# A state-space block on one core: convolution, diagonals, biases, residual and tree walk change engines, and the softplus corrections go by chunks

## The chip, the core and the metric

One core of one Trainium2 chip runs the whole program. The metric is the time of one execution in device microseconds (us); lower is better. The kernel before has three runs. The profile is of one execution of it, and its times count from the first instruction.

The engines here are TensorE (PE, with its weight loads as PEld), VectorE (DVE), ScalarE (ACT), GpSimd (POOL) and SyncE (SP), which only issues DMAs. SBUF is the memory that they work in, PSUM the one that TensorE writes.

## What is computed

Sixteen sequences of 192 tokens (64 from image patches, 128 from a suffix match over text ids) and 192 channels go through one layer. Cut to what matters:

```
x   = layer_norm(layer_norm(h))
xh, z = x @ in_proj_w.T                      # 384 + 384 channels
for dr in (forward, backward):
    xc = silu(causal_conv1d(xh, 4 taps) + b)
    dt_r, B, C = xc @ x_proj_w.T             # 12, 16, 16
    dt = softplus(dt_r @ dt_proj_w.T + b)
    s[t] = exp(dt*A) * s[t-1] + (dt*xc) * B  # 384 x 16 states
    y  = sum_n s*C + xc*Dskip
m = out_proj((y_f + y_b) * silu(z)) + x
m = fc2(gelu(fc1(layer_norm(m)))) + fc2_b + m
h = h + m
v = layer_norm(h);  logits = v @ nodes_in.T   # 21 nodes
out = h + (tree walk of 11 levels: gelu(logit) of each node reached) @ nodes_out
```

## The kernel before

The sequences go in eight blocks of two (384 columns: 2 x 192). A block is 48 phases, numbered `q` from 0 to 47: 2 directions, 3 chunks of 128 channels, 8 pairs of states. The first 24 phases are the forward direction (dr 0). Each phase passes the same ring:

- ScalarE writes the decays `exp(dt*A)` for 768 elements, two ACTIVATE of 382 (`decays`, L528), four phases ahead.
- TensorE writes the scan's input to one of two pairs of PSUM banks (`fill`, L728): `diagB` is B spread on a diagonal (one 64x64 diagonal for each of 16 states, 3 parts), `dtuT` is dt*u turned to rows. The fill of phase q+1 waits for scan q-1.
- VectorE scans (`scan`, L903), 128x768, reading decay from SBUF and the input from PSUM.
- GpSimd multiplies by C (`product`, L383), 128x768, both operands in SBUF.
- TensorE adds the products up in PSUM (`reduce`, L742), three phases later.

All else is put between the rings of the phases, by tables that name the phase. On TensorE, `PRE_PE` and `POST_PE` name what is done at the end of iteration q, which is in this order: fill(q+1), reduce(q-3), pre, post. PRE uses are in PSUM bank 6 and prepare the next block (H0 to H2, Z0 to Z2: halves of the input projection; XP; DF and DB: the dt projection forward and backward; UF and UB: transposes of dt*u; BTF and BTB: of B; Y0 to Y2: folding of y). POST uses are in bank 7 and finish the block before (OUTP, NORM_T, FC1, FC2, FFF_T, LOGITS, COEF_T, FFF_OUT). A bank is given back by the engine that takes it (`pre_free`, `post_free`), and TensorE waits for that in its order. Every engine works strictly in its own order.

Of the work around the ring:

- Convolution: ScalarE writes for each chunk four products of a tap with the projected columns (`prods`, L441, 12 in a block), and GpSimd adds them (`conv`, L236 and L239, 18 adds of 128x384 in phases 17 to 29). In the prologue VectorE adds them.
- Diagonals: TensorE turns B, ScalarE copies it to `bt` (L456), GpSimd multiplies it with the mask (`diagonal`, L371, 6 of 128x1024 in a block, phases 13 to 15 and 42 to 44).
- Softplus (`soft`): ScalarE takes relu and abs from PSUM (L466, L467), then exp, 1+e and ln over 1152 columns (L510, L516, L517), and VectorE corrects the rounding in three steps of 1152 columns (L880, L883, L886) and multiplies dt by u in three of 384 (`dt_times_u`, L892). For the next block's forward direction ScalarE does it in phase 37 and VectorE in phases 39 to 41; for this block's backward direction in phases 6 and 8 to 10.
- Bias and rows: VectorE adds the fc2 bias (L962) and, after each of the two FC2 parts, the block's input `h` (L935).
- Walk of the tree: VectorE, 18 small instructions in phases 39 to 41 (`walk`, L975 to L999).

Of `USES`, each pair (block, use) has a running number that the semaphores count.

Of the kernel before, what the change touches and what calls it, by code (L numbers as in the profile page):

```python
# [1114 lines left out]
```

## Time and profile before

| | us |
|---|---|
| median of 3 runs | 1414.99 |
| lowest, highest | 1414.31, 1416.54 |
| the profiled execution, its own time | 1416.54 |
| its span from first to last instruction | 1414.7 |
| mean granted clock of TensorE | 0.884 of full |

The first scan begins at 112.8 us, the last at 1350.6 us. Blocks 1 to 6 are nearly equal, and block 4 (740.0 to 900.4 us) stands for them. Its phases 0, 8, 12, 17, 24, 32 and 41 start at 740.0, 761.5, 779.2, 791.5, 811.4, 844.0 and 874.2 us, and block 5 starts at 900.4 us. A row of a timeline gives start, length, engine, line, operation, what is written and read, and in brackets how long the engine had been idle before and for whom. Lengths of neighbours overlap a little; the distance between starts is what an instruction takes of its engine.

### The profile page before, as it was taken

To read this page: it belongs to the slowest core of one execution; us is meant where nothing else is said; L and a number is where in the kernel's file an instruction comes from. 1 tells how busy PE (TensorE), PEld (TensorE's weight loads), DVE (VectorE), ACT (ScalarE), POOL (GpSimd) and SP (SyncE) were. 2 spreads that over 40 slices of the span, in tenths; PEclk is the share of its full clock that TensorE was granted. 3 is DMA by queue.
4 is the path that set the end of the run, shared out by engine and by line. 5 is a ranking of instruction groups with operands and counts; after the bars stand their busy time and mean duration, and the time that the engine had idled before them with its cause. 6 is when DMAs were issued, how large, how long until landed. Compare 5 with 4: busy or idle time off the path is not lost.

```text
span 1414.7 us, 24057 instructions
## 1 busy us (share of the span) xinstructions
PE 1142.9 (81%) x9544; PEld 631.5 (45%) x9544; DVE 1037.8 (73%) x974; ACT 852.6 (60%) x1497; POOL 988.3 (70%) x675
## 2 busy tenths in 40 slices
PE   2428977998878977998878977999778978989874
PEld 2305434554445543554445534555444534555433
DVE  6237758787788788787788787786878787787921
ACT  0148656766837766666747667567757667567511
POOL 0545896879576985779666985869756885768620
PEclk9657989999989998999879998999979998899975
DMA  6040111102020201202020100202020110202000
GB/s 192 12 124 1 37 54 33 60 12 79 3 98 1 80 13 33 67 4 87 2 87 13 61 30 25 76 1 91 2 79 21 46 45 25 77 1 90 2 9 8
DMA packets 32185, 63.00 MB, mean 45 GB/s; under 512 B 6429, under 2 KB 14730, under 8 KB 31946
## 3 DMA queue, kind: packets, MB, share of 16 engines
q1 hardware_dynamic: 30794, 59.89, 13.0%
q0 software_dynamic: 1280, 1.58, 0.7%
q8 instruction: 75, 1.23, 0.4%
q14 instruction: 36, 0.29, 0.1%
HBM read 58.71 MB, written 2.75 MB: 43 GB/s over the span
## 4 chain that ended last, share of the span: by engine, by line
PE 46%; DVE 19%; issue 14%; ACT 12%; POOL 8%; DMA 1%; SPq 0%; DVEq 0%; POOLq 0%; ACTq 0%
PE ps L728 14%; PE ps L742 13%; DVE hring L903 5%; DVE dtu L892 4%; POOL hring L383 4%; PE ps L635 4%; PE ps L672 3%; PE ps L655 3%; DVE gl L883 2%; ACT decay L528 2%; PE ps L694 2%; PE ps L662 1%; POOL xc L239 1%; ACT dt L466 1%; PE ps L623 1%
## 5 line engine op out<-in xcount | busy, mean ns | idle before, releaser
L383 POOL TENSOR_TENSOR hring<-hring,crep 128x768 f32<-128x768 f32 x384 | 717.6, 1879 | 283.8 <-DVE hring L903 283.2
L903 DVE TENSOR_TENSOR_SCAN hring<-decay,ps 128x768 f32<-128x768 f32 x384 | 665.3, 1749 | 220.6 <-PE ps L728 216.1
L728 PE MATMUL ps<-diagB,dtuT 64*128 64x128 f32 x4608 | 410.7, 306 | 75.7 <-DVE hring L903 74.9
L528 ACT ACTIVATE decay<-dt,a_neg 128x382 f32<-128x382 f32 x768 | 416.6, 608 | 42.7 <-DVE hring L903 42.1
L728 PEld LDWEIGHTS ps<-diagB,dtuT 64*128 64x128 f32 x4608 | 331.0, 202 | 239.1 <-DVE hring L903 147.6
L742 PE MATMUL ps<-hring,ident 64*64 64x384 f32 x3072 | 356.2, 536 | 19.5 <-POOL hring L383 18.0
L742 PEld LDWEIGHTS ps<-hring,ident 64*64 64x64 f32 x3072 | 86.3, 138 | 78.6 <-issue 18.2
L541 ACT ACTIVATE yhalf<-ps 128x384 f32<-128x384 f32 x96 | 41.7, 486 | 116.9 <-PE ps L742 116.9
L371 POOL TENSOR_TENSOR diagB<-mask,bt 128x1024 f32<-128x1024 f32 x48 | 96.8, 2018 | 14.6 <-DVE dt L886 14.6
L635 PE MATMUL ps<-x1T,w_in 96*128 96x384 f32 x192 | 92.4, 568 | 6.9 <-ACT prods L441 4.4
L239 POOL TENSOR_TENSOR xc<-xc,prods 128x384 f32<-128x384 f32 x84 | 77.0, 926 | 0.0
L935 DVE TENSOR_TENSOR hh<-hh,h 128x384 f32<-128x384 f32 (+1 forms) x16 | 74.1, 4633 | 0.6
L655 PE MATMUL ps<-yhalf,mask 128*64 128x384 f32 x192 | 70.7, 499 | 1.1 <-ACT yhalf L541 1.1
L662 PE MATMUL ps<-ident,dtu 128*128 128x128 f32 x144 | 31.6, 338 | 41.0 <-DVE dtu L892 38.2
L892 DVE TENSOR_TENSOR dtu<-dt,xc 128x384 f32<-128x384 f32 x48 | 62.4, 1351 | 0.3
L635 PEld LDWEIGHTS ps<-x1T,w_in 96*128 96x128 f32 x192 | 30.7, 199 | 64.6 <-issue 53.7
L474 ACT ACTIVATE dtuT<-ps 128x384 f32<-128x384 f32 x48 | 23.5, 490 | 58.7 <-PE ps L662 58.7
L672 PE MATMUL ps<-w_out,yz 128*128 128x192 f32 (+1 forms) x192 | 38.2, 403 | 21.6 <-DVE hh L927 20.9
L644 PE MATMUL ps<-xdbl,w_dt 44*128 44x384 f32 x96 | 46.1, 562 | 8.7 <-ACT dtu L467 8.1
L662 PEld LDWEIGHTS ps<-ident,dtu 128*128 128x128 f32 x144 | 17.9, 164 | 77.3 <-issue 69.1
L502 ACT ACTIVATE xc<-xc 128x1152 f32<-128x1152 f32 x16 | 17.7, 1155 | 53.1 <-POOL xc L239 51.5
L528 ACT ACT_TABLE_LOAD x38 | 48.8, 1283 | 0.7
(122 smaller groups left out, 1094.2 us busy)
## 6 DMA issues: line engine op xcount, KB each, us to landing
crep<-c_rows SPq DMA_DIRECT2D x128, 384.0 KB, 3.4
decay<-in_x_pad SPq DMA_DIRECT2D x2, 1024.0 KB, 7.3
crep<-in_patches SPq DMA_DIRECT2D x1, 2048.0 KB, 9.6
out<-hh SPq DMA_DIRECT2D x16, 96.0 KB, 2.5
c_rows<-xdbl SPq DMA_DIRECT2D x64, 6.0 KB
out<-hh SPq DMA_DIRECT2D x16, 48.0 KB, 2.5
w_in<-in_w_in SPq DMA_DIRECT2D x1, 576.0 KB
w_fc<-in_w_fc SPq DMA_DIRECT2D x2, 288.0 KB
```

The lines of the kernel that those rows point to most:

```text
L239: ins = eng.tensor_tensor(dst, dst, moved, ALU.add)
L371: g.tensor_tensor(diagB[:, dr, p, :].rearrange("p (n t) -> p n t", t=SPAN), mask[:, :].rearrange("p (a t) -> p a t", a=1).broadcast_to([12 ...
L383: g.tensor_tensor(h, h, crep[:, i, :], ALU.mult).then_inc(S["prodd"], 1)
L528: ins = a(dst[:, :, n, 0:L - 1], src, ACT.Exp, scale=a_neg[:, dr, c, 2 * i + n:2 * i + n + 1])
L635: ins = mm(PRE, w_in[:, part, e * 128:(e + 1) * 128], x1T[:, part, :], start=(part == 0), stop=(part == 1))
L655: ins = mm(ps[part * 64:part * 64 + 64, 6, 0:COLS], mask[:, :], yhalf[:, y, part, :], start=(j == 0), stop=(j == 1), tile_position=(0, par ...
L672: ins = mm(ps[rows, 7, col:col + width], x[:, at:at + rows.stop - rows.start], w, start=(i == 0), stop=(i == len(terms) - 1), tile_positio ...
L728: ins = mm(bank[:, :, p, :], dtuT[rows, dr, p, c * 128:(c + 1) * 128], diagB[rows, dr, p, 2 * i * SPAN:(2 * i + 2) * SPAN], start=True, st ...
L742: ins = mm(ps[odd * 64:odd * 64 + 64, 4 + h, 0:COLS], lhs[rows, rows], rhs(odd)[rows], start=start, stop=stop, tile_position=(h * 64, odd ...
L892: ins = v.tensor_tensor(natural(dtu[:, c, :]), by_part(dt[:, dr, c, :]), by_part(xc[:, dr, c, :]), ALU.mult)
L903: v.tensor_tensor_scan(hring[:, Q % HRING, :][:, way], decay[:, Q % DECAYS, dr:dr + PHASE][:, way], filled[:, way], 0.0, ALU.mult, ALU.add ...
L935: v.tensor_tensor(x, x, h0[:, (kk * TILES + t) * DIM:(kk * TILES + t + n) * DIM] .rearrange("p (t d) -> p t d", d=DIM), ALU.add).then_inc( ...
```

## The change

The convolution moves to VectorE: `conv(kk, c, i)` reads the projected columns from PSUM, one tensor_scalar to `mid` and six scalar_tensor_tensor for each chunk (21 in a block of 384 columns). For this, `x1T` is padded by three zero columns on either side of a sequence and doubled, H is 396 columns wide and stays in PSUM until its seventh instruction is through. The twelve ACTIVATE of `prods` go. The diagonals move to VectorE and read B straight from PSUM; the ACTIVATE of `bt` goes. The bias is added to `h` and then `h` to the rows by GpSimd (`add_bias`, `add_rows`), two instructions of 128x576. The walk is done by GpSimd in 25 small instructions, with adds in place of the two reductions, in phases 41 to 43, from a copy of the logits that ScalarE makes. The softplus corrections and dt*u stay on VectorE, in 12 instructions of 384 columns for each direction, in nine slots. ScalarE has one ACTIVATE more for each softplus (-1). The next block's backward softplus is now prepared before that block starts, so the prologue has both directions of block 0. The transposes of dt*u go by chunk and not by part, and Y0, Y2 and the transposes of B go through bank 7. Tables of phases are new.

```diff
+CONV_AT = ({10: (0, 1, 2, 3), 11: (4, 5, 6)}, {15: (0, 1, 2, 3), 16: (4, 5, 6)}, {21: (0, 1, 2, 3), 22: (4, 5, 6)})
-SILU_AT = 30
-SOFT_B_AT, SOFT_F_AT = 6, 37
-SOFT_V = ({39: (0,), 40: (1,), 41: (2,)}, {8: (0,), 9: (1, 2)})
-DIAG_AT = ((42, 43, 44), (13, 14, 15))
+SILU_AT = 23
+SOFT_F_AT, SOFT_B_AT = 32, 45
+SOFT = (((0, 0),), ((0, 1), (1, 0)), ((0, 2),), ((0, 3), (1, 1)), ((1, 2),), ((1, 3), (2, 0)), ((2, 1),), ((2, 2),), ((2, 3),))
+SOFT_V_F_AT, SOFT_V_B_AT = 33, 46
+DIAG_AT = ({36: (0, 1), 37: (2,)}, {13: (0, 1), 14: (2,)})
-ROWS_AT, GELU_AT, WALK_AT = 7, 26, (39, 40, 41)
+ROWS_AT, BIAS_AT, RESID_AT, GELU_AT, WALK_AT = 7, 8, 17, 22, (41, 42, 43)
...
 @block.gpsimd
+            def add_rows(kk):
+                pool.wait_ge(S["res_b"], kk + 1)
+                at_least(pool, "m_ready", kk + 1)
+                x = hh[:, :, :].rearrange("p t d -> p (t d)")
+                g.tensor_tensor(x, x, h0[:, kk * TILES * DIM:(kk + 1) * TILES * DIM], ALU.add).then_inc(S["res_h"], 1)
...
 @block.scalar
+                a(one_e[:, :, :], dtu[:, :, :], ACT.Identity, bias=1.0).then_inc(S["soft_o"], 1)
+                a(gl[:, :, :], dtu[:, :, :], ACT.Ln, bias=1.0)
+                act.wait_ge(S["soft_o"], m + 1)
+                a(one_e[:, :, :], one_e[:, :, :], ACT.Identity, bias=-1.0).then_inc(S["soft_l"], 1)
...
                 elif u == LOGITS:
+                    at_least(act, "coef_ready", kk)
+                    a(logit[:, :, :].rearrange("p t n -> p (t n)"), POST[:, 0:TILES * NODES], ACT.Identity)
...
                 if i == DF[-1]:
                     soft(0, 0)
+            soft(0, 1)
...
 @block.vector
+            def diagonals(kk, dr, parts):
+                at_least(dve, "post_full", post_count(*((kk, BTB) if dr else (kk - 1, BTF))) + 1)
+                at_least(dve, "filled", PHASES * (kk - 1) + PHASES // 2 * (dr + 1))
+                for p in parts:
+                    ins = v.tensor_tensor(
...
+            def conv(kk, c, i):
+                n = (CONVS - 1) * (CH * kk + c)
+                x = padded(ps[:, 6, 0:PER * WIDE])
+                if i == 0:
+                    at_least(dve, "pre_full", pre_count(kk - 1, H[c]) + 1)
+                    ins = v.tensor_scalar(padded(mid[:, :]), x[:, :, MARGIN:MARGIN + L], taps[:, c, TAPS - 1:TAPS],
+                                          chan[:, 0, c:c + 1], ALU.mult, ALU.add)
...
+                for c, step in SOFT[q + 2] if q + 2 < len(SOFT) else ():
+                    soft(k, 1, c, step)
+                if k < BLOCKS - 1:
+                    if SOFT_V_F_AT <= q < SOFT_V_F_AT + len(SOFT):
+                        for c, step in SOFT[q - SOFT_V_F_AT]:
+                            soft(k + 1, 0, c, step)
+                    if q >= SOFT_V_B_AT:
+                        for c, step in SOFT[q - SOFT_V_B_AT]:
+                            soft(k + 1, 1, c, step)
```

On VectorE, the end of block 1 before, from the scan of phase 39 on (L903 are scans, L880, L883 and L886 the corrections, L892 dt*u, L912 the gate, the rest the walk):

```order
L903 SCALAR_TENSOR_TENSOR hring<-decay,ps 128x768 x9
L880 SCALAR_TENSOR_TENSOR diagB<-diagB,dtu 128x1152
L981 TENSOR_SCALAR go_r<-ps 128x63
L984 TENSOR_SCALAR go_l<-go_r 128x63
L985 TENSOR_TENSOR go_r<-go_r,act_l 128x63
L986 TENSOR_TENSOR go_l<-go_l,act_l 128x63
L987 COPY tree<-go_l 128x6
L988 COPY tree<-go_r 128x6
L903 SCALAR_TENSOR_TENSOR hring<-decay,ps 128x768
L912 TENSOR_TENSOR yz<-ps,gate 128x384
L883 TENSOR_TENSOR gl<-gl,diagB 128x1152
```

And now, from phase 33 on (L989 are scans, L934, L937, L940 the corrections, L944 dt*u, L953 the diagonals):

```order
L934 TENSOR_TENSOR one_e<-one_e,dtu 128x384
L989 SCALAR_TENSOR_TENSOR hring<-decay,ps 128x768
L937 TENSOR_TENSOR gl<-gl,one_e 128x384
L934 TENSOR_TENSOR one_e<-one_e,dtu 128x384
L989 SCALAR_TENSOR_TENSOR hring<-decay,ps 128x768
L940 TENSOR_TENSOR dt<-dt,gl 128x384
L989 SCALAR_TENSOR_TENSOR hring<-decay,ps 128x768
L944 TENSOR_TENSOR dtu<-dt,xc 128x2x3x64
L937 TENSOR_TENSOR gl<-gl,one_e 128x384
L953 TENSOR_TENSOR diagB<-mask,ps 128x1024 x2
L989 SCALAR_TENSOR_TENSOR hring<-decay,ps 128x768
```

The walk has left VectorE, the corrections begin six phases earlier and lie between many scans, and the diagonals have come among them.

On GpSimd, the middle of block 1 before (L383 are products, L236 and L239 adds of the convolution, L361 to L363 a layer norm's powers):

```order
L383 TENSOR_TENSOR hring<-hring,crep 128x768
L236 TENSOR_TENSOR xc<-prods 128x384 x2
L383 TENSOR_TENSOR hring<-hring,crep 128x768
L239 TENSOR_TENSOR xc<-xc,prods 128x384
L383 TENSOR_TENSOR hring<-hring,crep 128x768
L239 TENSOR_TENSOR xc<-xc,prods 128x384 x2
```

And now, phases 41 to 44 (L435 are products, the rest the walk's three parts; the third has 13 instructions, the first three of which are shown):

```order
L398 TENSOR_SCALAR go_r<-logit 128x63
L399 TENSOR_TENSOR go_r<-go_r,act_l 128x63
L400 TENSOR_SCALAR go_l<-go_r 128x63
L401 TENSOR_TENSOR go_l<-go_l,act_l 128x63
L392 TENSOR_TENSOR tree<-tree,go_l 128x6
L392 TENSOR_TENSOR tree<-tree,go_r 128x6
L435 TENSOR_TENSOR hring<-hring,crep 128x768
L392 TENSOR_TENSOR tree<-tree,go_l 128x6x2
```

GpSimd has no convolution in phases 17 to 29 any more, and between products 40 and 43 it now has the walk.

## Rows read from the trace of the kernel before

**Rows 1.** The page, part 1: TensorE's busy time, share and instructions.

```profile
PE 1142.9 (81%) x9544; PEld 631.5 (45%) x9544; DVE 1037.8 (73%) x974; ACT 852.6 (60%) x1497; POOL 988.3 (70%) x675
```

**Rows 2.** Stretches of block 4: length, each engine's busy time, granted clock, DMA.

```profile
739.90:761.40 21.50, 20.64 (x192) 10.99 (x193) 16.30 (x17) 15.45 (x27) 16.28 (x13) 1.00 0.13 34
761.40:779.00 17.60, 14.71 (x113) 8.86 (x112) 15.92 (x12) 10.31 (x20) 10.20 (x5) 0.90 0.00 1
779.00:791.80 12.80, 12.80 (x136) 7.07 (x133) 11.44 (x15) 8.53 (x18) 10.47 (x8) 1.00 0.00 1
791.80:811.40 19.60, 19.42 (x178) 10.37 (x174) 12.00 (x8) 14.85 (x31) 19.60 (x15) 1.00 0.26 86
811.40:844.00 32.60, 23.27 (x202) 12.64 (x198) 27.40 (x21) 21.31 (x32) 28.38 (x25) 0.90 0.14 47
844.00:874.50 30.50, 27.55 (x247) 14.81 (x247) 23.42 (x26) 25.74 (x43) 18.04 (x10) 0.93 0.04 13
874.50:900.40 25.90, 20.42 (x142) 11.21 (x146) 20.17 (x20) 10.20 (x20) 18.90 (x10) 0.68 0.27 94
```

**Rows 3.** Timeline of TensorE in phases 20 and 21 of block 4.

```profile
804.70 0.94 PE L728 MATMUL ps<-diagB,dtuT 64*128 64x128 f32 x12
805.57 0.88 PE L742 MATMUL ps<-hring,ident 64*64 64x384 f32 x8
806.37 1.56 PE L694 MATMUL ps<-pT,w_fc 96*128 96x384 f32 x4
...
809.53 0.91 PE L635 MATMUL ps<-x1T,w_in 96*128 96x384 f32 x2
```

**Rows 4.** Timeline of VectorE in phase 29 of block 4.

```profile
827.34 9.73 DVE L935 TENSOR_TENSOR hh<-hh,h 128x384 f32<-128x384 f32 x1
```

**Rows 5.** Timeline of GpSimd at that time.

```profile
827.77 0.94 POOL L239 TENSOR_TENSOR xc<-xc,prods 128x384 f32<-128x384 f32 x1
...
834.85 1.81 POOL L383 TENSOR_TENSOR hring<-hring,crep 128x768 f32<-128x768 f32 x1
```

**Rows 6.** Timeline of TensorE right after it.

```profile
838.79 1.65 PE L728 MATMUL ps<-diagB,dtuT 64*128 64x128 f32 x12 [6.86 <-DVE hring L903]
840.37 1.56 PE L742 MATMUL ps<-hring,ident 64*64 64x384 f32 x8
```

**Rows 7.** Timeline of ScalarE in phases 38 and 39, the forward softplus.

```profile
858.52 1.16 ACT L510 ACTIVATE dtu<-dtu 128x1152 f32<-128x1152 f32 x1
...
862.18 1.16 ACT L517 ACTIVATE gl<-dtu 128x1152 f32<-128x1152 f32 x1
```

**Rows 8.** Timeline of VectorE in phases 39 to 41.

```profile
863.38 2.62 DVE L880 SCALAR_TENSOR_TENSOR diagB<-diagB,dtu 128x1152 f32<-128x1152 f32 x1 [0.48 <-ACT gl L517]
...
870.18 0.53 DVE L912 TENSOR_TENSOR yz<-ps,gate 128x384 f32<-128x384 f32 x1
870.63 2.74 DVE L883 TENSOR_TENSOR gl<-gl,diagB 128x1152 f32<-128x1152 f32 x1
...
877.23 4.69 DVE L892 TENSOR_TENSOR dtu<-dt,xc 128x384 f32<-128x384 f32 x3
```

**Rows 9.** Groups of instructions by line: count, busy and mean ns, idle before.

```profile
L655 PE MATMUL ps<-yhalf,mask 128*64 128x384 f32 x192 | 70.7, 499 | 1.1 <-ACT yhalf L541 1.1
...
L363 POOL TENSOR_TENSOR pnb<-prs,pnegm 128x3 f32<-128x3 f32 x16 | 3.1, 193 | 1.3
```

**Rows 10.** Timeline of VectorE in the prologue.

```profile
96.60 1.36 DVE L880 SCALAR_TENSOR_TENSOR diagB<-diagB,dtu 128x1152 f32<-128x1152 f32 x1 [20.18 <-ACT gl L517]
...
105.61 4.47 DVE L854 TENSOR_SCALAR h<-h,flag 128x192 f32<-128x192 f32 x12
112.75 1.75 DVE L903 TENSOR_TENSOR_SCAN hring<-decay,ps 128x768 f32<-128x768 f32 x1 [2.67 <-ACT decay L528]
```

**Rows 11.** Timeline of VectorE at the end: first and last of 18 walk instructions.

```profile
1402.41 0.22 DVE L981 TENSOR_SCALAR go_r<-ps 128x63 f32<-128x63 f32 x1 [8.80 <-ACT act_l L564]
...
1405.54 0.17 DVE L999 SCALAR_TENSOR_TENSOR tree<-act_l,tree 128x3 f32<-128x3 f32 x1
```

More of the change, by code:

```diff
@@ new lines @@
+PRE_TAKE = {2: Z0, 4: Z1, 5: UB[0], 6: X1[0], 7: UB[1], 8: X1[1], 13: UB[2], 19: Z2, 27: XP, 29: DF[0], 30: DF[1],
+            31: DF[2], 38: UF[0], 39: DB[0], 40: UF[1], 41: DB[1], 43: UF[2], 44: DB[2]}
+NEXT = (*X1, *H, XP, *DF, UF[0], DB[0], UF[1], DB[1], UF[2], DB[2])
+NEXT = tuple(sorted(NEXT))
+USES = [(-1, i) for i in NEXT] + [(k, i) for k in range(BLOCKS) for i in range(Y1 + 1)
+                                  if k < BLOCKS - 1 or i not in NEXT]
+Y2, OUTP, BTB, NORM_T, FC1, FC2, FFF_T, LOGITS, BTF, Y0, COEF_T, FFF_OUT = \
+    0, (1, 2), 3, (4, 5), (6, 7, 8), (9, 10), (11, 12), 13, 14, 15, 16, (17, 18)
@@ new lines @@
+POST_TAKE = {10: OUTP[0], 11: OUTP[1], 16: NORM_T[0], 17: NORM_T[1], 19: FC1[0], 20: FC1[1], 21: FC1[2], 26: FC2[0],
+             27: FC2[1], 32: FFF_T[0], 33: FFF_T[1], 34: LOGITS, 45: COEF_T, 46: FFF_OUT[0], 47: FFF_OUT[1]}
+POSTS = [(-1, BTF)] + [(k, i) for k in range(BLOCKS + 1) for i in range(FFF_OUT[1] + 1)
+                       if (k if i == Y2 or i in BEHIND else k < BLOCKS - (i == BTF))]
+BY_ACT = (*NORM_T, *FC1, *FFF_T, LOGITS, COEF_T)
+def parts_of(i):
+    return 2 if i in (*Z, *H, Y1) else CH if i == XP else 1
@@ L625, in turn, with fold @@
                 return ins
+            def fold(bank, k, c, part):
+                at_least(pe, "y_taken", UNITS * k + CH + c + 1)
+                for j, y in enumerate((c, CH)):
+                    ins = mm(ps[part * 64:part * 64 + 64, bank, 0:COLS], mask[:, :], yhalf[:, y, part, :],
+                             start=(j == 0), stop=(j == 1), tile_position=(0, part * 64))
+                return ins
             def pre(k, i, part):
@@ new lines, in _ @@
+                if q == Y_AT[2] and k:
+                    gate_y(k - 1, 2)
+                if q in Y_AT[:2]:
+                    gate_y(k, Y_AT.index(q))
+                if q in DIAG_AT[1]:
+                    diagonals(k, 1, DIAG_AT[1][q])
+                if k < BLOCKS - 1:
+                    if q == LN_AT[0]:
+                        stats(k + 1)
+                    for c in range(CH):
+                        for i in CONV_AT[c].get(q, ()):
+                            conv(k + 1, c, i)
+                    if q in DIAG_AT[0]:
+                        diagonals(k + 1, 0, DIAG_AT[0][q])
@@ L1041, in _ @@
+                if k:
+                    if POST_TAKE.get(q) in (*OUTP, *FC2, *FFF_OUT):
+                        post(k - 1, POST_TAKE[q])
+                    for which, at in enumerate((NORM0_AT, NORM1_AT)):
+                        if q == at[0]:
+                            post_stats(k - 1, which)
             last = BLOCKS - 1
@@ L1049, in _ @@
             post_stats(last, 1)
-            for part in range(3):
-                walk(last, part)
             post(last, FFF_OUT[0])
```

525 lines of the change are left out of this document (240 added, 285 removed).

## Prediction, before the result was known

> **What bounds the kernel now.** I read the page's busy shares first, then the stretches of one block, then the timelines where the stretches are long. TensorE is the busiest engine at 81% [rows 1], but no engine is busy throughout, so the question is which one sets the pace in which stretch. [rows 2] give that for block 4. In phases 17 to 23 TensorE is busy for 19.42 of 19.60 us at the full clock. [rows 3] show why: at that clock a fill takes 0.87 us of the engine (distance of two starts) and a reduce 0.80, so 1.67 in each phase, two matmuls of a projection take 0.85 and the four of a first-layer chunk 1.49. GpSimd is just as busy there (19.60) with the adds of the convolution, but the phases come at TensorE's distances. So taking the adds from GpSimd shortens nothing in these phases.
>
> In phases 24 to 31 the length is 32.60 and TensorE is busy for only 23.27. Here the add of `h` to the rows stands: 9.73 us for 384 columns [rows 4], while GpSimd goes on through its queue until 836.66 [rows 5]; VectorE goes on only then, and TensorE waits 6.86 us and comes back at half the clock, with 1.65 for a fill [rows 6]. Phases 39 to 41 wait for softplus and walk. In both, VectorE is what the others wait for.
>
> **The unit prices.** A scan takes 1.67 of VectorE (two neighbours in the profile begin that far apart). A two-input operation from PSUM with 384 columns lasts 0.53 and lets the next begin after 0.45 [rows 8]; I take 0.47. A correction of 1152 columns lasts 1.36 with GpSimd idle [rows 10], so one of 384 is a third and a little: 0.47 too. But beside a product they wait: 2.74 and 2.62 for the same 1152 columns, and three of dt*u take 4.69 [rows 8] where three free ones are 1.4. From these I take that the second correction in a slot waits for the product that was released meanwhile: 1.65 more. A diagonal of 1024 columns lies between 0.47 and 1.36: 1.15. GpSimd's smallest instruction lasts 0.19 [rows 9]; with its semaphore 0.28.
>
> **The change, stretch by stretch**, for a block in the middle. Where VectorE leads I add its instructions, where TensorE leads its matmuls.
>
> Phases 0 to 7, now 21.5. Eight scans 13.4, nine corrections or dt*u 4.2, two slots with a second one 3.3, stats 1.9, a gate 0.5: 23.3. Phases 4 and 5 each have a half fold of y on TensorE (four matmuls, 1.43; their mean 0.499 is in [rows 9]) and need 3.55 rather than 2.2: 2.6. Sum 25.9, **4.4 longer**.
>
> Phases 8 to 11, now 17.7. They lose the whole-block corrections and dt*u. Left are four scans, seven instructions of convolution 3.5, two adds 0.9, and some 2.3 in which TensorE's output projection leads: 13.4, **4.3 shorter**.
>
> Phases 12 to 16, now 12.3: five scans 8.4, statistics 1.9, three diagonals 3.45, seven of convolution 3.5: 17.2, **4.9 longer**. TensorE leads there today, busy for all of 12.80 [rows 2]; under 17 its work is no longer the limit.
>
> Phases 17 to 23, now 19.9: TensorE has 7 x 1.67, three chunks of FC1 4.5, three projections 2.5 and 0.8 for the skip, and a little less: 20.2, **as now**. It hides the convolution's last 3.5.
>
> Phases 24 to 31, now 32.6: the wait of 9.73 and its echo are gone. TensorE's work at full clock is 22.6; it waits some 1.7 for silu, which comes behind gelu and two table loads. 24.3, **8.3 shorter**. This is the gain of the change.
>
> Phases 32 to 40, now 30.2: nine scans 15.0, eleven corrections 5.2, three second ones 5.0, three diagonals 3.45: 28.6. To this comes a **new wait**. ScalarE's softplus from exp to ln took 4.8 (858.52 to 863.34, [rows 7]); the added ACTIVATE makes it 6.0, and VectorE asks for it one phase after ScalarE's place in the tables, where it was two. I get the start of exp 0.6 us after scan 32 has begun and its end 5.0 after scan 33 is done. Behind this, LOGITS on TensorE waits for a copy that ScalarE makes after its softplus, and the clock falls as in [rows 6]: 1.9. Two half folds of y add 1.7. 37.2, **7.0 longer**. The walk's part in this stretch is out.
>
> Phases 41 to 47, now 26.2: seven scans 11.7, four corrections with one second 3.5, gates and final adds 1.9, together 17.1. The walk is now on GpSimd between products: 25 x 0.28 is 7.0. Its result comes 13 us after scan 41 has begun; COEF_T stands in iteration 44 of TensorE, and behind it the fill for phase 46, so scan 46 is 2.9 late. The backward softplus follows COEF's copy on ScalarE and VectorE waits 3.9 for it; gates and the last folds wait 2.4. 26.3, **as now**.
>
> The sum: +4.4 -4.3 +4.9 +0.3 -8.3 +7.0 +0.1 = **+4.1 for a block** (164.5 against 160.4), +24.6 for blocks 1 to 6. Block 0 has no work of the block before; What is then missing I price at 24: the folds of Y2 2.6, output projection and its adds 3.2, two sets of statistics 3.8, FC1 4.5, FC2 and its adds 5, the walk's lateness 2.9, last adds and waits 2. So 140 against 144.9 now: -5. Block 7 prepares nothing and has neither softplus wait: -6.
>
> **Prologue.** The first scan begins at 112.75 [rows 10]. Convolution by one bank in turn with TensorE costs 1.4, B's transposes 0.5, the added ACTIVATE 1.2; then after the first softplus ScalarE and TensorE alternate three times over a transpose and a dt projection (4 us each where three transposes took 4.5 in all), and a second softplus of 7.3 with its table loads follows before any decay, while the text mask (4.47 today, 2.9 unhindered) comes after it. First scan at 126: **+13.5**. **End.** The walk took 3.3 (1402.41 to 1405.71, [rows 11]) and will take 7; an add is saved: **+3**.
>
> Total 24.6 - 5 - 6 + 13.5 + 3 = +30. The profiled execution took 1416.54, which is 1.55 above the median of the runs; 1414.99 + 30 gives **1445**.
>
> **Rule and row.** The chip's port between VectorE and GpSimd shows in [rows 4, 5]: a VectorE instruction with two SBUF inputs that was ready at 827.34 did not run after the GpSimd instruction then running, but after seven more, when the queue was empty. The Trainium skill (SBUF — State Buffer, "SBUF: two separate sides") calls it an exclusive lock, given to whichever starts first, while the other blocks for the whole instruction. By that rule a wait is at most one product, 1.8; by the row it lasts as long as GpSimd has work in hand. My sum has one product for each, as GpSimd has little in hand in the slots; were it the row's way everywhere, the second rival's price holds.
>
> The Trainium skill (VectorE: DVE Perf Modes, "The TRN2 errata") gives a VectorE instruction a fixed 120 cycles from PSUM and 58 from SBUF; an estimate from it is 0.53 for each of 21 steps of convolution in place of the 0.47 of the trace, 1.2 in a block, and the sum would be 1453.
>
> **Rivals.** First, *faster*: ScalarE is ready in time. It may run four phases ahead and loses twelve ACTIVATE in a block, against two won. If softplus ends before VectorE asks, the waits of 5.0 and 3.9 go in seven blocks, -62: 1383. The point from which it decides is half: if both waits together are under some 4.5 a block, the change is no loss. For it speaks that ScalarE is busy for only 60% [rows 1]; against it that exp cannot start before the last dt projection of phase 31 and that in [rows 7, 8] VectorE came late by 0.48 even with a distance of two phases. 0.17, and with half of it at 1414.
>
> Second, *slower still*: corrections wait for GpSimd's queue as in [rows 4], or the clock stays low, since TensorE has only 1.67 of work in phases of 4.3. Each of the twelve single corrections of a block waiting one product more, half the time, is 0.9 x 12 x 7 = 76; a third of that gives 1470. 0.17.
>
> Third, *no change*: VectorE's work does not add as I say, since a late phase is made up where TensorE led; the loss of 4.1 a block and half the prologue fall away: 1416. 0.08.
>
> **The numbers.** Forecast 1445 with 0.58. Range 1400 to 1475: its ends are three quarters of the first rival's price (45 of 62) and the second rival with some room. About 0.1 lies outside on either side. 0.2% is 2.8 us, about what a measurement of this kernel can tell from no change. Faster 0.20 (the first rival and part of the third), same 0.07, slower 0.73.
>
> **What will show it.** The first scan near 126. Blocks of 164 between first scans, and in them phases 24 to 31 at 24 and 32 to 40 at 37. Idle time of VectorE before its first correction, put down to ScalarE, near 5 and 4 us a block. TensorE waiting for GpSimd's tree at COEF_T. Chunk corrections of 0.5 and of 2.2 in about equal shares of singles and seconds. I am wrong if the blocks are under 160, which the softplus waits alone could bring about, or if the convolution's steps last more than 0.6.

## The result, and the profile after

| | us |
|---|---|
| before, on the same chips (4 runs) | 1415.26 (1414.31 to 1416.54) |
| after (4 runs) | 1442.76 (1442.04 to 1444.93) |
| ratio | 1.0196, 95% interval 1.0179 to 1.0214 |
| span of the profiled execution | 1440.2 (before 1414.7) |
| mean granted clock of TensorE in it | 0.876 (before 0.884; the other three runs of the changed kernel had 0.878 to 0.886) |

The changed kernel is 27.5 us slower; 1445 was forecast. The page's first part, to be read beside [rows 1]:

```profile
PE 1163.3 (81%) x9544; PEld 640.4 (44%) x9544; DVE 1060.8 (74%) x1102; ACT 824.6 (57%) x1409; POOL 849.2 (59%) x717
```

VectorE has 128 instructions and 23 us more, GpSimd 139 us less. What GpSimd's relief is worth by itself no run shows. The stretches of block 4 show where the time is now. They answer to [rows 2]: the same phases, the same columns (length, busy time of PE, PEld, DVE, ACT, POOL, then granted clock, DMA share, GB/s).

```profile
759.60:784.10 24.50, 22.01 (x183) 10.70 (x183) 22.95 (x27) 11.45 (x24) 15.79 (x12) 0.93 0.09 28
784.10:797.80 13.70, 13.31 (x123) 8.29 (x127) 11.41 (x14) 8.22 (x18) 9.99 (x6) 1.00 0.01 1
797.80:815.30 17.50, 13.89 (x140) 7.73 (x136) 17.29 (x25) 8.71 (x17) 10.17 (x9) 0.97 0.01 2
815.30:836.20 20.90, 19.84 (x156) 9.85 (x156) 15.72 (x16) 11.31 (x19) 12.57 (x8) 0.95 0.34 116
836.20:861.00 24.80, 22.43 (x198) 13.44 (x202) 16.34 (x20) 18.87 (x32) 15.34 (x11) 0.93 0.11 33
861.00:897.40 36.40, 26.82 (x225) 16.22 (x223) 28.58 (x23) 25.32 (x41) 18.28 (x11) 0.77 0.00 1
897.40:923.40 26.00, 23.61 (x182) 11.98 (x180) 17.39 (x16) 19.00 (x30) 20.31 (x33) 0.87 0.30 107
```

Phases 24 to 31, which were 32.60 us, are 24.80: the 9.73 us add of [rows 4] is gone. Phases 8 to 11 are 3.9 shorter. Against that, phases 0 to 7, 12 to 16, 17 to 23 and 32 to 40 are longer by 3.0, 4.7, 1.3 and 5.9. In phases 12 to 16 VectorE is busy for 17.29 of 17.50 where TensorE was busy throughout before: the engine that leads has changed. In phases 32 to 40 no engine is busy throughout, and the clock is at 0.77. The timeline of VectorE shows two causes there (L934, L937, L940 are corrections, L944 dt*u, L953 diagonals, L989 scans; a slot is what stands between two scans):

```profile
869.36 0.56 DVE L934 TENSOR_TENSOR one_e<-one_e,dtu 128x384 f32<-128x384 f32 x1 [4.49 <-ACT one_e L553]
...
871.50 0.54 DVE L937 TENSOR_TENSOR gl<-gl,one_e 128x384 f32<-128x384 f32 x1
871.95 2.17 DVE L934 TENSOR_TENSOR one_e<-one_e,dtu 128x384 f32<-128x384 f32 x1
```

The first correction waits 4.49 us for ScalarE's softplus, whose last ACTIVATE is the one that the change added (L553). The second correction of a slot lasts 2.17 where the first lasts 0.54. TensorE in the same microseconds:

```profile
872.18 2.46 PE L714 MATMUL ps<-w_fin,pT 96*128 96x21 f32 x16 [6.17 <-ACT pT L596]
874.57 1.65 PE L780 MATMUL ps<-diagB,dtuT 64*128 64x128 f32 x12
...
893.12 0.88 PE L794 MATMUL ps<-hring,ident 64*64 64x384 f32 x8
893.93 0.55 PE L704 MATMUL ps<-ident,dtu 128*128 128x128 f32 x3
894.41 1.50 PE L671 MATMUL ps<-yhalf,mask 128*64 128x384 f32 x4
...
910.13 0.80 PE L760 MATMUL ps<-ident,tree 128*21 128x128 f32 x3 [2.17 <-POOL tree L410]
910.86 1.65 PE L780 MATMUL ps<-diagB,dtuT 64*128 64x128 f32 x12
```

LOGITS (L714) waits 6.17 us for ScalarE's copy of the transposed rows, which is queued behind the softplus, and the fill after it takes 1.65, nearly twice the 0.87 of [rows 3]: it runs at 1.2 GHz, the lower of the two clock levels, and not at 2.4 (granted 0.50 from 871.9 to 876.3). COEF_T (L760) waits 2.17 for the walk, now on GpSimd, and again the next fill is at half clock. Behind it VectorE's next softplus wait:

```profile
912.56 1.75 DVE L989 TENSOR_TENSOR_SCAN hring<-decay,ps 128x768 f32<-128x768 f32 x1 [3.61 <-PE ps L780]
917.26 0.56 DVE L934 TENSOR_TENSOR one_e<-one_e,dtu 128x384 f32<-128x384 f32 x1 [2.94 <-ACT one_e L553]
```

By line, over the whole execution, the groups of VectorE (count, busy time, mean ns, idle time before them):

```profile
L934 DVE TENSOR_TENSOR one_e<-one_e,dtu 128x384 f32<-128x384 f32 x48 | 73.4, 1529 | 81.3 <-ACT one_e L553 81.3
L953 DVE TENSOR_TENSOR diagB<-mask,ps 128x1024 f32<-128x1024 f32 x48 | 56.4, 1202 | 8.8 <-PE ps L735 8.8
L978 DVE SCALAR_TENSOR_TENSOR xc<-ps,taps,xc 128x384 f32<-128x384 f32 x96 | 53.8, 604 | 0.0
L937 DVE TENSOR_TENSOR gl<-gl,one_e 128x384 f32<-128x384 f32 x48 | 50.1, 1044 | 0.1
...
L1033 DVE TENSOR_SCALAR pnegm<-pmv 128x3 f32<-128x3 f32 x16 | 11.4, 712 | 0.5
```

And the prologue of VectorE, to be read beside [rows 10]:

```profile
75.44 0.68 DVE L967 TENSOR_SCALAR mid<-ps,taps,chan 128x384 f32<-128x384 f32 x1 [3.10 <-PE ps L687]
...
102.48 0.56 DVE L934 TENSOR_TENSOR one_e<-one_e,dtu 128x384 f32<-128x384 f32 x1 [10.82 <-ACT one_e L553]
...
125.25 0.56 DVE L934 TENSOR_TENSOR one_e<-one_e,dtu 128x384 f32<-128x384 f32 x1 [16.20 <-ACT one_e L553]
...
129.66 1.75 DVE L989 TENSOR_TENSOR_SCAN hring<-decay,ps 128x768 f32<-128x768 f32 x1
```

The first correction comes 5.9 us later than before (96.60), and the first scan 27.2 after it instead of 16.2, with a second softplus between them; moving that one (below) took 7.6 of these 11.0 away.

### The profile page after: what moved, and what is told of

The parts are those of the page before. It is cut to its first block, busy times and chain, and to the rows that moved or that the text cites. A ratio compares the mean times of both kernels' runs of the same rounds, so it can differ in the third digit from the quotient of the medians.

```text
span 1440.2 us, 24176 instructions
## 1 busy us (share of the span) xinstructions
PE 1163.3 (81%) x9544; PEld 640.4 (44%) x9544; DVE 1060.8 (74%) x1102; ACT 824.6 (57%) x1409; POOL 849.2 (59%) x717
## 4 chain that ended last, share of the span: by engine, by line
PE 47%; DVE 20%; ACT 14%; issue 11%; POOL 6%; DMA 1%; SPq 0%; DVEq 0%; POOLq 0%; ACTq 0%
PE ps L780 13%; PE ps L794 13%; DVE hring L989 9%; PE ps L714 5%; ACT decay L564 3%; POOL hring L435 3%; PE ps L671 3%; PE ps L746 3%; DVE diagB L953 2%; PE ps L687 2%; DVE xc L978 2%; PE ps L683 2%; PE ps L696 2%; PE ps L692 1%; DVE gl L937 1%
## 5 line engine op out<-in xcount | busy, mean ns | idle before, releaser
L435 POOL TENSOR_TENSOR hring<-hring,crep 128x768 f32<-128x768 f32 x384 | 715.1, 1873 | 458.3 <-DVE hring L989 453.3
L989 DVE TENSOR_TENSOR_SCAN hring<-decay,ps 128x768 f32<-128x768 f32 x384 | 665.5, 1746 | 160.2 <-PE ps L780 158.9
L794 PE MATMUL ps<-hring,ident 64*64 64x384 f32 x3072 | 361.3, 543 | 0.8 <-ACT yhalf L578 0.5
L934 DVE TENSOR_TENSOR one_e<-one_e,dtu 128x384 f32<-128x384 f32 x48 | 73.4, 1529 | 81.3 <-ACT one_e L553 81.3
L794 PEld LDWEIGHTS ps<-hring,ident 64*64 64x64 f32 x3072 | 86.8, 139 | 59.3 <-issue 19.5
L1019 DVE TENSOR_TENSOR hh<-ps,hh 128x384 f32<-128x384 f32 (+1 forms) x48 | 21.7, 452 | 68.2 <-PE ps L714 44.7
L500 ACT ACTIVATE dt<-ps,chan 128x384 f32<-128x384 f32 x48 | 27.8, 580 | 65.0 <-PE ps L696 65.0
L953 DVE TENSOR_TENSOR diagB<-mask,ps 128x1024 f32<-128x1024 f32 x48 | 56.4, 1202 | 8.8 <-PE ps L735 8.8
L683 PE MATMUL ps<-x1T,w_in 96*128 96x384 f32 x96 | 52.6, 634 | 3.5 <-DVE yz L998 3.5
L687 PE MATMUL ps<-x1T,w_in 96*128 96x396 f32 x96 | 48.2, 593 | 8.9 <-DVE xc L978 8.1
L978 DVE SCALAR_TENSOR_TENSOR xc<-ps,taps,xc 128x384 f32<-128x384 f32 x96 | 53.8, 604 | 0.0
L937 DVE TENSOR_TENSOR gl<-gl,one_e 128x384 f32<-128x384 f32 x48 | 50.1, 1044 | 0.1
L714 PE MATMUL ps<-w_fin,pT 96*64 96x21 f32 (+1 forms) x128 | 18.6, 321 | 37.6 <-ACT pT L596 37.6
L671 PEld LDWEIGHTS ps<-yhalf,mask 128*64 128x64 f32 x192 | 23.6, 146 | 43.5 <-issue 43.2
```

Of the source, the lines that this page charges most:

```text
L435: g.tensor_tensor(h, h, crep[:, i, :], ALU.mult).then_inc(S["prodd"], 1)
L671: ins = mm(ps[part * 64:part * 64 + 64, bank, 0:COLS], mask[:, :], yhalf[:, y, part, :], start=(j == 0), stop=(j == 1), tile_position=(0, ...
L683: ins = mm(PRE, w_in[:, part, e * 128:(e + 1) * 128], padded(x1T[:, k % 2, part, :])[:, :, MARGIN:MARGIN + L], start=(part == 0), stop=(pa ...
L687: ins = mm(ps[:, 6, 0:PER * WIDE], w_in[:, part, c * 128:(c + 1) * 128], x1T[:, (k + 1) % 2, part, :], start=(part == 0), stop=(part == 1))
L714: ins = mm(ps[rows, 7, col:col + width], x[:, at:at + rows.stop - rows.start], w, start=(i == 0), stop=(i == len(terms) - 1), tile_positio ...
L794: ins = mm(ps[odd * 64:odd * 64 + 64, 4 + h, 0:COLS], lhs[rows, rows], rhs(odd)[rows], start=start, stop=stop, tile_position=(h * 64, odd ...
```

## The experiments

All were compared with the kernel before on the same chip, whose median stayed between 1415 and 1417. The changed kernel did not run beside them, so distances from its 1442.76 are good to some 2 us, as that kernel's median moved by 1.5. The stretches given are means of blocks 1 to 6.

**The fourth ACTIVATE of softplus taken back.** VectorE subtracts the 1 itself.

```diff
-                a(gl[:, :, :], dtu[:, :, :], ACT.Ln, bias=1.0)
                 act.wait_ge(S["soft_o"], m + 1)
-                a(one_e[:, :, :], one_e[:, :, :], ACT.Identity, bias=-1.0).then_inc(S["soft_l"], 1)
+                a(gl[:, :, :], dtu[:, :, :], ACT.Ln, bias=1.0).then_inc(S["soft_l"], 1)
...
-                    v.tensor_tensor(w, w, e, ALU.subtract).then_inc(S["soft_v"], 1)
+                    v.scalar_tensor_tensor(w, w, -1.0, e, ALU.add, ALU.subtract).then_inc(S["soft_v"], 1)
```

> The changed kernel without the third ScalarE step of each softplus; VectorE's first correction takes the -1 in as a scalar_tensor_tensor of the same 384 columns. Theory (VectorE waits for ScalarE's softplus at phases 33 and 46, 4.5 and 2.9 us a block): each of the 14 waits inside blocks gets 1.15 shorter and the prologue 2.3: 1443 - 16 - 2 = 1425. Rival (the waits only take the place of another limit, TensorE or a bank): within 4 us of 1443.

(Its "third step" is the one called the fourth here: exp, +1, ln, -1.)

Measured: 1423.12 us, ratio 1.0061 (1.0034 to 1.0089), 20 us less than the changed kernel; its six runs lie between 1418.8 and 1431.3. The wait before the first forward correction went from 4.49 to 3.44. But phases 32 to 40 stayed at 36.6: in blocks 2 to 6 the gain was lost in that same stretch. TensorE in the experiment, at the place of L794 at 893.12 above, and then VectorE:

```profile
881.90 1.56 PE L793 MATMUL ps<-hring,ident 64*64 64x384 f32 x8
883.39 0.90 PE L703 MATMUL ps<-ident,dtu 128*128 128x128 f32 x3
884.22 2.00 PE L670 MATMUL ps<-yhalf,mask 128*64 128x384 f32 x4
```

```profile
887.13 1.75 DVE L988 TENSOR_TENSOR_SCAN hring<-decay,ps 128x768 f32<-128x768 f32 x1 [1.21 <-PE ps L779]
```

The two stretches of TensorE in the same columns as above, first the experiment's, then the changed kernel's:

```profile
881.90:886.15 4.25, 4.25 (x17) 1.46 (x16) 4.02 (x4) 2.37 (x5) 2.64 (x2) 0.61 0.01 2
893.10:895.80 2.70, 2.70 (x16) 0.98 (x15) 2.70 (x4) 2.55 (x6) 0.79 (x1) 1.00 0.00 0
```

The same reduce, transposes and fold took 0.88, 0.55 and 1.50 in the changed kernel, all at the full clock. Here the reduce, the transposes and the beginning of the fold still ran at the half (granted 0.61 over the three), and scan 41 came 1.21 late. The gain of the whole came from elsewhere: the first scan went from 129.7 to 128.0, block 0 from 142.6 to 135.5, and blocks 1 to 6 together from 978.4 to 968.2. Of these 10.2 us, 8.6 fall at COEF_T: from scan 45 to scan 46 it takes 2.76 in the mean instead of 4.20, since GpSimd's walk starts 0.4 after the late scan 41 and not 1.7, so that in block 4 COEF_T waits for nothing and the next fill runs at the full clock. This 8.6 is the least sure part: from block to block that distance is 2.2 or 5.4 in the experiment and 2.6, 3.3 or 5.4 in the changed kernel.

**Only bias and rows to GpSimd**, on the kernel before: `add_bias` and `add_rows` as in the change, here in phases 10 and 16, all else as it was.

```diff
+                if k and q == BIAS_AT:
+                    add_bias(k - 1)
+                if k and q == RESID_AT:
+                    add_rows(k - 1)
...
-                    v.tensor_tensor(x, x, h0[:, (kk * TILES + t) * DIM:(kk * TILES + t + n) * DIM]
-                                    .rearrange("p (t d) -> p t d", d=DIM), ALU.add).then_inc(S["h1_sum"], 1)
```

> The kernel before with one part of the change alone: GpSimd adds the fc2 bias to the block's input in phase 10 and that to the rows in phase 16, VectorE's two adds of h (L935) and the bias (L962) are out. Theory (the 9.7 us add that waited for GpSimd's queue is what phases 24 to 31 lose): these phases fall from 32.6 to about 25 us and the total by 7 x 8 and some more for the bias: 1350. Rival (the wait for the port moves with the add, GpSimd being full in phases 17 to 29): 1400 or more.

Measured: 1400.26 us, ratio 0.9894 (0.9878 to 0.9911). It gains 15 and not 65. Phases 24 to 31 fell only from 32.4 to 29.3, and phases 32 to 40 rose from 30.5 to 32.6. The timeline of VectorE tells why (L972 is the negated mean, a tensor_scalar of three elements):

```profile
827.37 5.32 DVE L972 TENSOR_SCALAR pnegm<-pmv 128x3 f32<-128x3 f32 x1
832.60 5.25 DVE L923 TENSOR_TENSOR_SCAN hring<-decay,ps 128x768 f32<-128x768 f32 x3
```

GpSimd at the same time:

```profile
826.49 1.80 POOL L397 TENSOR_TENSOR hring<-hring,crep 128x768 f32<-128x768 f32 x1
828.26 0.86 POOL L240 TENSOR_TENSOR xc<-xc,prods 128x384 f32<-128x384 f32 x1
829.09 3.57 POOL L397 TENSOR_TENSOR hring<-hring,crep 128x768 f32<-128x768 f32 x2
```

The stall was inherited by the next instruction that needs SBUF in this way, however small: it waited for the product running at 827.37 and for three more instructions, until nothing was left in GpSimd's queue that could run, at 832.66.

**Bias, rows and the negated mean to GpSimd**, on the kernel before: one more line moves. It serves both norms of a block, so both negated means move, and not only the second that the expectation names.

```diff
+                g.tensor_scalar(pnegm[:, :], pmv[:, 0, :], -1.0, None, ALU.mult)
...
-                dve.wait_ge(S["post_v"], base + 2)
-                v.tensor_scalar(pnegm[:, :], pmv[:, 0, :], -1.0, None, ALU.mult).then_inc(S["post_stats"], 1)
```

> The kernel before with bias and rows on GpSimd as in the third kernel of the first four, and with the negated mean of the second norm (three elements, a tensor_scalar of VectorE that waited 5.3 us in GpSimd's queue in that run) made by GpSimd too. Theory A, formed from that run: silu on ScalarE waits 7.8 us for GpSimd's last convolution add, and the decays stand behind it, so without VectorE's wait the scans wait for ScalarE: not over 1.5 us a block, 1400 - 8 = 1392. Theory B (the wait for the port is the whole loss): 5 us a block, 1365.

Measured: **1370.82 us**, ratio 0.9680 (0.9664 to 0.9696), the fastest version, faster than both kernels. Phases 24 to 31 fell from 29.3 to 24.4, and the scan follows the statistics at once:

```profile
812.83 0.22 DVE L970 BATCH_NORM_AGGREGATE pmv<-pst 128x2 f32<-128x6 f32 x2
812.96 3.37 DVE L924 TENSOR_TENSOR_SCAN hring<-decay,ps 128x768 f32<-128x768 f32 x2
```

So 16 instructions of three elements were worth 29 us. The gain in phases 24 to 31 can be had without the rest of the change, if this line moves too, which the change left on VectorE. Theory A is refuted by the sum, but the wait that it names is there: phases 32 to 40 rose to 33.8, 3.2 more than in the kernel before, since ScalarE's silu waits for GpSimd's last convolution add and TensorE for silu. The timelines of ScalarE and TensorE:

```profile
814.79 2.22 ACT L523 ACTIVATE xc<-xc 128x1152 f32<-128x1152 f32 x2 [7.76 <-POOL xc L240]
```

```profile
817.15 0.85 PE L661 MATMUL ps<-xc,w_x 128*44 128x384 f32 x4 [2.29 <-ACT xc L523]
```

**The product nearly taken away**, on the changed kernel: GpSimd multiplies 8 of the 768 columns and leaves the rest out.

```diff
-                g.tensor_tensor(h, h, crep[:, i, :], ALU.mult).then_inc(S["prodd"], 1)
+                g.tensor_tensor(h[:, 0:8], h[:, 0:8], crep[:, i, 0:8], ALU.mult).then_inc(S["prodd"], 1)
```

> The changed kernel, in which GpSimd multiplies 8 of the 768 columns of each phase by C and leaves the other 760 as the scan wrote them (so most of this multiplication is left out; every wait stays). Theory: the second correction of a slot takes 2.17 us because it waits for the product that the scan before it released, so with the product nearly gone it takes 0.55, as a single one does; the statistics' three-element subtraction falls from some 0.8 to under 0.3. Six such seconds in a block are on the path (two in phases 0 to 7, three in 32 to 40, one in 41 to 47), 6 x 1.6 x 7 blocks is 67 us, so some 1375 us, if VectorE still leads afterwards. Rival: the second correction is long for another reason (its order behind a scan, the semaphore of the first): it stays at 2.1 and the time falls by under 15 us, to 1428 or more.

Measured, in a single run: 1366.47 us, 76 less. The groups of VectorE, beside those of the changed kernel:

```profile
L953 DVE TENSOR_TENSOR diagB<-mask,ps 128x1024 f32<-128x1024 f32 x48 | 56.5, 1205 | 8.6 <-PE ps L735 8.6
L978 DVE SCALAR_TENSOR_TENSOR xc<-ps,taps,xc 128x384 f32<-128x384 f32 x96 | 53.8, 605 | 0.0
...
L934 DVE TENSOR_TENSOR one_e<-one_e,dtu 128x384 f32<-128x384 f32 x48 | 26.7, 557 | 84.5 <-ACT one_e L553 84.5
L937 DVE TENSOR_TENSOR gl<-gl,one_e 128x384 f32<-128x384 f32 x48 | 25.9, 539 | 0.1
...
L1033 DVE TENSOR_SCALAR pnegm<-pmv 128x3 f32<-128x3 f32 x16 | 2.7, 170 | 0.6
```

Corrections fall from 1529 and 1044 ns to 557 and 539, and the subtraction of three elements from 712 to 170. Diagonals and convolution, which take one operand from PSUM, keep 1205 and 605. The long seconds are waits for the product beside them. This is an upper bound of their price, since the walk's and the reduces' wait for products went too: phases 32 to 40 fell by 3.7, 41 to 47 by 3.5, 0 to 7 by 2.8, while 17 to 23 rose by 1.2.

**The diagonals back to GpSimd**, on the changed kernel, with ScalarE's copy `bt` and one for each phase, one or two phases later.

```diff
+                if q in DIAG_AT[1]:
+                    diagonal(k, 1, DIAG_AT[1].index(q))
+                if q in DIAG_AT[0] and k < BLOCKS - 1:
+                    diagonal(k + 1, 0, DIAG_AT[0].index(q))
...
-                        diagonals(k + 1, 0, DIAG_AT[0][q])
```

> The changed kernel with the diagonals back on GpSimd (phases 14 to 16 and 37 to 39, from a copy of B that ScalarE makes), all else as changed. Theory (VectorE leads in phases 12 to 16 and 32 to 40, so three diagonals of 1.15 are 3.45 in each): 15 sets, some 0.8 of each given back where TensorE takes the lead: 1443 - 15 x 2.7 = 1403. Rival (GpSimd's 1.9 for each makes VectorE's two-input corrections wait for the port longer): 1425 or more.

Measured: 1384.51 us, ratio 0.9774 (0.9758 to 0.9791): 58 less than the changed kernel, where 40 had been expected, and faster than the kernel before. Phases 12 to 16 fell by 3.4, 32 to 40 by 3.6 (granted clock 0.85 in block 4, against 0.77), 17 to 23 by 1.0, 24 to 31 by 1.1, but 41 to 47 rose by 2.1. So nearly the whole 3.45 of each set comes back, and block 0 fell by 8.6. The timelines of GpSimd and then TensorE name the rise:

```profile
864.11 0.39 POOL L410 TENSOR_SCALAR go_r<-logit 128x63 f32<-128x63 f32 x1
```

```profile
874.75 0.80 PE L790 MATMUL ps<-ident,tree 128*21 128x128 f32 x3 [4.85 <-POOL tree L422]
```

Scan 41 begins at 860.28 there and the walk 3.8 later (1.7 in the changed kernel: 897.42 and 899.14), since GpSimd is behind by its diagonals. COEF_T then waits 4.85 where it waited 2.17.

**The walk back to VectorE**, on the changed kernel, in the same phases.

```diff
@@ gpsimd
-                    if q in WALK_AT:
-                        walk(k - 1, WALK_AT.index(q))
@@ vector
+                    if q in WALK_AT:
+                        walk(k - 1, WALK_AT.index(q))
```

> The changed kernel with the tree walk back on VectorE, in the same phases 41 to 43, all else as changed. Theory (COEF_T holds TensorE up for the walk, and the backward softplus follows it on ScalarE): the walk's result comes some 3 us sooner, phases 41 to 47 fall from 26.0 to 24, the end gets 3.5 shorter: 1443 - 14 - 3 = 1426. Rival (VectorE is the limit there and 3.6 us of walk add to it): 1455.

Measured: 1450.83 us, ratio 1.0237 (1.0199 to 1.0276). That is 8 more than the changed kernel, but the four runs lie between 1444.2 and 1455.2 and the interval meets that of the changed kernel (1.0179 to 1.0214): that it is slower is not shown, but the gain of 17 that the theory gave is excluded. Two of the walk's small instructions wait for a product:

```profile
913.63 1.76 DVE L995 TENSOR_TENSOR tree<-tree,go_l 128x24 f32<-128x24 f32 x1
...
917.67 1.81 DVE L1014 TENSOR_TENSOR tree<-tree,tsum 128x3 f32<-128x3 f32 x1
```

COEF_T starts 13.65 us after scan 41 (906.83 to 920.48), against 12.71 with GpSimd's 25 instructions (897.42 to 910.13). The theory, that on VectorE the walk's result comes 3 us sooner, falls: its two waits take 3.2. In the profiled run phases 41 to 47 are longer (26.7 against 25.4) and 0 to 7 too (25.2 against 24.1). Only the end gained, 3.7.

**Convolution steps 3 to 6 cut to one column per sequence** in blocks 1 to 7 (the rest of these columns is left out).

```diff
-                    ins = v.scalar_tensor_tensor(dst, x[:, :, at:at + L], taps[:, c, TAPS - 1 - s:TAPS - s],
-                                                 padded(mid[:, :]) if s == 1 else dst, ALU.mult, ALU.add)
+                    n0 = 1 if kk and i > 2 else L
+                    ins = v.scalar_tensor_tensor(dst[:, :, 0:n0], x[:, :, at:at + n0], taps[:, c, TAPS - 1 - s:TAPS - s],
+                                                 (padded(mid[:, :]) if s == 1 else dst)[:, :, 0:n0], ALU.mult, ALU.add)
```

> The changed kernel, with steps 3 to 6 of each convolution chunk cut to one column in blocks 1 to 7 (leaves that part of the convolution out). Twelve steps of 0.53 become about 0.1. Theory (VectorE leads in phases 10, 11, 15 and 16, TensorE in 20 and 21): 8 x 0.45 = 3.6 a block are saved, less some 1 where TensorE takes over, and little of the third chunk: 1443 - 7 x 2.6 = 1425. Rival (all convolution is hidden by TensorE): 1443. Rival (nothing of it is hidden): 1443 - 7 x 5.2 = 1407.

Measured: 1415.41 us, ratio 1.0003 (0.9987 to 1.0018), 27 less. Phases 8 to 11 and 12 to 16 fell by 1.3 and 1.6, for four steps each. Phases 24 to 31 rose by 1.1, and block 0, in which block 1 is prepared, fell by 7.0. Phases 17 to 23 fell by 1.9 as well, where I had the steps hidden behind TensorE; the row of block 4 answers to the one that begins at 815.30 above:

```profile
794.90:814.00 19.10, 19.10 (x168) 10.30 (x168) 14.11 (x16) 10.73 (x19) 13.79 (x8) 1.00 0.38 124
```

TensorE is busy throughout at the full clock; with the steps the clock is at 0.95, TensorE waits, and it takes 0.74 more for what by the program is the same work (the trace has 156 and 168 records of it).

**The second softplus of the prologue moved behind the first decays**, on the changed kernel; its corrections move to the phases of block 0.

```diff
-            soft(0, 1)
             act.wait_ge(S["zeros_set"], 1)
...
+            soft(0, 1)
```

> The changed kernel with one thing moved: in the prologue ScalarE writes the first four decays before block 0's backward softplus, and VectorE's corrections for it start in phase 2 of block 0. Theory (the second softplus in the prologue is 7 us of the 16.9 by which the first scan is later): first scan at 121 to 122, and 3 of that lost again in phase 2, where VectorE waits for softplus: 1443 - 5 = 1438. Rival (TensorE and ScalarE in turn over transposes and projections are the whole delay, the softplus is hidden): no change.

Measured: 1442.16 us, ratio 1.0192 (1.0170 to 1.0214), no measurable change against the changed kernel. The first scan came 7.6 us sooner, and block 0 took 5.9 longer. VectorE:

```profile
122.09 3.40 DVE L989 TENSOR_TENSOR_SCAN hring<-decay,ps 128x768 f32<-128x768 f32 x2 [8.77 <-ACT decay L564]
...
130.80 1.33 DVE L934 TENSOR_TENSOR one_e<-one_e,dtu 128x384 f32<-128x384 f32 x1 [1.53 <-ACT one_e L553]
...
138.92 1.75 DVE L989 TENSOR_TENSOR_SCAN hring<-decay,ps 128x768 f32<-128x768 f32 x1 [2.60 <-PE ps L780]
```

The softplus is ScalarE's work either way; put after the first decays, it makes VectorE wait inside block 0. A sooner first scan is no gain by itself.

**Three of these together**: diagonals on GpSimd, no fourth ACTIVATE, second softplus late.

```diff
+                    diagonal(k, 1, DIAG_AT[1].index(q))
...
-                a(one_e[:, :, :], one_e[:, :, :], ACT.Identity, bias=-1.0).then_inc(S["soft_l"], 1)
...
-            soft(0, 1)
             act.wait_ge(S["zeros_set"], 1)
...
+            soft(0, 1)
```

> The changed kernel with three parts altered: diagonals on GpSimd, no third ScalarE step in softplus, block 0's backward softplus after the first decays. Theory (the three work at different places, so their gains add): 1443 - 40 - 19 - 5 = 1379, which would be faster than both kernels. Rival (they share a limit): 1395 or more.

Measured: 1378.35 us, ratio 0.9737 (0.9721 to 0.9753). The gains of the parts (58, 20 and 1) do not add up: it is 64 below the changed kernel, not 79. Blocks 1 to 6 together are 934.9 against 935.4 with the diagonals alone, where the fourth ACTIVATE alone had taken off 10.2. Its 8.6 at COEF_T is what does not come again: from scan 45 to scan 46 it is 8.05 in both, with COEF_T waiting 4.84 and 4.85 for GpSimd's walk. The other 5 are missing in the prologue with block 0 (5.7 gained where 8.9 and 1.7 were), which no run takes apart.

## Why the prediction was right, and where it missed

Direction and size came out: 1442.8 measured, 1445 forecast, and slower for most of the reasons given. The terms, as differences of the spans in us:

| term | forecast | measured |
|---|---|---|
| first scan | +13.5 | +16.9 |
| block 0 | -5 | -2.3 |
| blocks 1 to 6 | +24.6 | +15.0 |
| block 7 | -6 | -7.6 |
| from the last scan to the end | +3 | +3.6 |
| sum | +30 | +25.5 |

The sum is nearer than its terms. They miss by 3.4, 2.7, -9.6, -1.6 and 0.6, and these largely cancel; that 1445 lies within 3 us of the result is in part luck.

The stretches, means of blocks 1 to 6, forecast and measured: 25.9 and 24.1; 13.4 and 13.7; 17.2 and 17.5; 20.2 and 21.0; 24.3 and 24.9; 37.2 and 36.6; 26.3 and 25.4.

- **The gain in phases 24 to 31** was right in size (24.3 against 24.9), and for its reason: with the rows alone on GpSimd the stall moved on to the negated mean, and only with that gone too was the stretch 24.4. The changed kernel got there in another way: GpSimd has no convolution queued in these phases, so there is nothing to wait for.
- **Phases 12 to 16** were right by their addition on VectorE: with the diagonals on GpSimd the stretch fell by 3.4, and 3.45 was their price.
- **Phases 32 to 40**: softplus late, 5.0 forecast and 4.49 measured in block 4; LOGITS behind it and the half clock, as forecast. Second corrections were priced at 0.47 + 1.65 and took 2.17. Taking away the product shows that the cause is the one given.
- **Mis-sized: phases 0 to 7.** The forecast added 2.6 for phases in which TensorE's folds lead; VectorE's busy time is 22.95 of 24.50 there, so the excess was 1.55. This and the last stretch (backward softplus wait 3.9 forecast, 2.94 measured) came out 1.8 and 0.9 a block below the forecast and phases 32 to 40 another 0.6, 20 us in six blocks; the other stretches came out longer and give 11 back, which leaves the 8.6 us by which the six blocks together are under 6 x 164.5. Another 1.0 is that block 4 was 0.2 below the mean of the blocks before.
- **Mis-sized: the convolution step**, 0.47 forecast. The starts of L978 lie 0.53 apart (792.77 and 793.30), and it lasts 604 ns in the mean. "More than 0.6" was named as a sign of being wrong: it came, by 4 ns, and the small price was indeed wrong. The Trainium skill (VectorE: DVE Perf Modes, "The TRN2 errata"), from whose fixed cycles I had 0.53 as an estimate, was the better guide for this one step; the trace agrees. Its sum of 1453 was further off than 1445, since other terms erred the other way.
- **Failed: "It hides the convolution's last 3.5"** in phases 17 to 23. Shortening the steps there gave 1.9. TensorE's work alone is 19.1; with VectorE's bursts between the scans it waits, and its clock is at 0.95 and not 1.00. The terms written for this stretch also add up to 19.5 and not to 20.2, so the 21.0 measured is 1.5 above them.
- **Mis-sized: the prologue.** Up to the first correction I had 1.4 + 0.5 + 1.2 = 3.1, and it took 5.9. A chunk of convolution recurs each 7.05 us instead of 5.11, as each waits 3.10 for a projection that shares its bank: 3.9 for two distances, of which an earlier start gives back 2.0; the last chunk has 1.0 more of steps, from it to ScalarE's copy of XP 1.8 more pass, and the ACTIVATE is 1.2. From there to the first scan 10.4 was forecast and 11.0 measured.
- **Mis-sized: block 0**, which I let off too much of the rest's work; no run takes that term apart.

**The rivals.** The *faster* one (ScalarE in time) did not come: VectorE idled 81.3 us before L934, about 27 of it in the prologue (10.82 and 16.20), so some 7.7 a block in seven blocks, above its deciding point of 4.5. Of *slower still*, single corrections did not wait for a queue (0.54), but the clock part is real at one place: the experiment on the fourth ACTIVATE lost its gain in phases 32 to 40 to a half clock that lasted longer. *No change* fell with the blocks. Of the signs named, TensorE did wait for GpSimd's tree at COEF_T, and corrections were short or long as said: all 44 second ones in the blocks last 2.2, no single one does.

**Rule and row.** The Trainium skill (SBUF — State Buffer, "SBUF: two separate sides") has the lock of the shared port go to whichever starts first and the other block for the whole instruction. In the changed kernel and in the experiment with the walk on VectorE every long correction and both long walk instructions overlap one product and no more (2.17 - 0.5, 1.76, 1.81), as the rule says; after the products beside the corrections GpSimd's next instruction comes 1.85 us or more later. The kernel before goes beyond the rule: 9.73 us over the product then running and seven more instructions, 5.32 with the rows on GpSimd. There the measurement decides. But it does not show that the wait always lasts until GpSimd's queue is empty. In phase 12 of block 1 of the kernel before, the negated mean waited for the running product alone, though a diagonal followed it at once:

```profile
300.18 0.77 DVE L958 TENSOR_SCALAR pnegm<-pmv 128x3 f32<-128x3 f32 x1
```

```profile
299.10 1.82 POOL L383 TENSOR_TENSOR hring<-hring,crep 128x768 f32<-128x768 f32 x1 [2.43 <-DVE hring L903]
300.88 1.90 POOL L371 TENSOR_TENSOR diagB<-mask,bt 128x1024 f32<-128x1024 f32 x1
```

With the diagonals back on GpSimd a correction likewise waited for one diagonal (2.25 us, at 543.39), though a product followed at once. All waits over several instructions stand where products and convolution adds follow each other; what decides between the two ways stays open.

## What to carry to other kernels

Before moving work off VectorE because one instruction stalls there, look at which VectorE instruction takes its place: beside GpSimd's row of products and convolution adds the next tensor_tensor or tensor_scalar on SBUF inherited the stall, even one of three elements, while scans, batch-norm statistics and instructions with one operand in PSUM did not. Keep such instructions out of those phases, or give them to GpSimd itself. And read a part's worth by undoing it, or doing it, alone: bias and rows with the negated mean were worth -46 on the kernel before, while the diagonals alone cost the changed kernel 58. They put VectorE ahead of TensorE in phases 12 to 16 and lengthened phases 32 to 40, where VectorE was late already and TensorE's clock fell. The parts do not add up (64 and not 79 for three of them), so the 27.5 us can't be shared out among all parts of the change.
